# Turning the next tile's tokens in the weighting bank, normalising ahead of the moments, and q/k projections as three fp32r products

### What does this kernel compute?

```python
h = h + L0_attn(layernorm(h))          # WKV recurrence, 16 heads of 8
h = h + L0_ffn(layernorm(h))           # gated SiLU FFN, int8-valued weights, hidden 384
h = h + L1_attn(layernorm(h))          # below
h = h + L1_ffn(layernorm(h))           # 8 experts of 512, gates = logits kept from the 3072nd smallest of all up

def L1_attn(x):                        # x 16 x 256 x 128; 16 heads, latent 32
    c_q, c_kv = x @ W_DQ, x @ W_DKV
    Qc, Qr = heads(c_q @ W_UQ), rope(heads(c_q @ W_QR))        # 8 and 4 channels a head
    Kc, Kr = heads(c_kv @ W_UK), rope(x @ W_KR)                # Kr shared by all heads
    V = heads(c_kv @ W_UV)
    scores = clip(concat(Qc, Qr) @ concat(Kc, Kr).T, -80, 80)  # causal, 256 x 256
    weights = softmax(where(causal, scores, -inf) / sqrt(12))
    return (weights @ V) @ W_O

def L1_ffn(x):
    logits = x @ gate_weight.T
    gates = logits * (logits >= sort(logits.ravel())[3071])
    return sum_e gates[..., e] * (gelu(x @ w1[e].T + b1[e]) @ w2[e].T + b2[e])
```

### Which lines change?

- The next tile's tokens are turned into bank 0, right after the scores of `m = 3`, and copied by ScalarE before its exponentials; only tile 1 is still turned into bank 7 at the end of the step. Weighting at `m = 3` waits for the copy.
- The tokens are kept as a rounded half `axh` (ScalarE), the full `ax` (a second ScalarE copy), and the rest `axl` (a subtraction on GpSimd). The q/k weights are split into `wqk_hi` and `wqk_lo` during set-up on VectorE.
- Each projection half is hi x hi + lo x hi + hi x lo in fp32r, in place of one fp32 product. Values and gate logits stay fp32.
- `normalise` and `add_blocks` stand ahead of `joined_moments` on VectorE; the last causal scores come after the first unmasked ones at every `m`.
- The causal and unmasked parts of `probs` now lie in two contiguous ranges, and the masked quarter has no room in it any more; `axh` and `axl` have 2 x 512 columns each.

```diff
@@ -137,7 +139,9 @@
         xn = sb("xn", [P, 2, TB, C])
         shift = sb("shift", [P, 2, TB])

-        wqkv = sb("wqkv", [P, SIDES * HALVES * P + WIDE])
+        wqk_hi = sb("wqk_hi", [P, SIDES * HALVES * P], R32)
+        wqk_lo = sb("wqk_lo", [P, SIDES * HALVES * P], R32)
...
         used[0] += 2 * P
         xn4 = cut("xn4", TILE, ("p (j c) -> p j c", dict(j=TB)))
+        axh = cut("axh", 2 * TILE, ("p (a t) -> p a t", dict(a=2)), R32)
+        axl = cut("axl", 2 * TILE, ("p (a t) -> p a t", dict(a=2)), R32)
         used[0] = after_experts
         vx = cut("vx", 2 * TB * HEADS * SLOT, ("p (a n q i s) -> p a n q i s", dict(a=2, n=TB, q=HEADS // 2, i=2)))
-        probs = cut("probs", 2 * 2 * 16 * P, ("p (a u q c i t) -> p a u q c i t", dict(a=2, u=2, q=4, c=2, i=2)))
+        probs = cut("probs", 2 * BLOCKS * P, ("p (a n t) -> p a n t", dict(a=2, n=BLOCKS)))
         ot = cut("ot", 2 * SEQS * 2 * T, ("p (a b w t) -> p a b w t", dict(a=2, b=SEQS, w=2)))
         otok = cut("otok", 2 * P, ("p (h d) -> p h d", dict(h=2 * HEADS)))
...
@@ -282,8 +289,12 @@
             return dense[:, n % RING, HALVES * side:HALVES * side + HALVES, :]


+        def value_bank(t):
+            return 7 if t else 0
+
+
         def turn_bank(t):
-            return 7 if t else 0
+            return 7 if t == 1 else 0

...
+            def low_tokens(t, par):
+                pool.wait_ge(a_x, t + 1)
+                if t >= 2:
+                    pool.wait_ge(a_proj, (t - 1) * STEPS)
+                pool.tensor_tensor(axl[:, par, :], ax[:, par, :], axh[:, par, :].bitcast(F32), ALU.subtract).then_inc(ax_lo, 1)

...
@@ -588,7 +610,10 @@
                         own_norm()
                     if live(s) and m % 2 == 0:
                         rotate(s * STEPS + steps_at(m)[1])
-
+                    if m == 3 and live(s + 1):
+                        low_tokens(s + 1, 1 - par)
+
+            low_tokens(0, 0)
             tile_steps(pool, phase3, 1)
...
@@ -690,6 +715,9 @@
                 if t >= 2:
                     act.wait_ge(a_vdone, 2 * (t - 1))
                     act.wait_ge(a_proj, (t - 1) * STEPS)
+                act.activation(axh[:, par, :], ps[:, turn_bank(t), :], ACT.Copy).then_inc(ax_hi, 1)
+                if t >= 2:
+                    act.wait_ge(ax_lo, t - 1)
                 act.activation(ax[:, par, :], ps[:, turn_bank(t), :], ACT.Copy).then_inc(a_x, 1)
...
@@ -751,6 +779,8 @@
                         copy_oT(n)
                     if s == 0 and m >= 2:
                         copy_v(s, par, m - 2)
+                    if m == 3 and s >= 1 and live(s + 1):
+                        turned_tokens(s + 1, 1 - par)
                     if live(s - 1):
                         exp_diagonal(k, 0)
                     if live(s):
@@ -763,8 +793,8 @@
                         copy_v(s, par, m // 2)
                     if m == 3 and s == NT - 1:
                         copy_own()
-                    if m == 3 and live(s + 1):
-                        turned_tokens(s + 1, 1 - par)
+                    if m == 3 and s == 0:
+                        turned_tokens(1, 1)
                     if live(s - 1):
                         exp_diagonal(k, 1)
...
             def combined_weights():
-                kp, vp = 2 * HALVES * P, SIDES * HALVES * P
+                kp = 2 * HALVES * P
                 dve.wait_ge(comb, 1)
-                dve.tensor_copy(wqkv[:, 0:kp], ps[:, 7, :]).then_inc(comb_copied, 1)
+                dve.tensor_copy(wqk_hi[:, 0:kp], ps[:, 7, :]).then_inc(split_ready, 1)
                 dve.wait_ge(comb, 3)
-                dve.tensor_copy(wqkv[:, vp:vp + P], ps[:, 6, T:T + P]).then_inc(comb_copied, 1)
+                dve.tensor_copy(wvals[:, 0:P], ps[:, 6, T:T + P]).then_inc(comb_copied, 1)
+                dve.wait_ge(split_ready, 1)
+                dve.tensor_tensor(wqk_lo[:, 0:kp], ps[:, 7, :], wqk_hi[:, 0:kp].bitcast(F32), ALU.subtract).then_inc(comb_copied, 1)


             def combined_keys():
                 kp, vp = 2 * HALVES * P, SIDES * HALVES * P
                 wk = wts[:, W_KROPE:W_KROPE + HALVES * P]
-                dve.tensor_tensor(wqkv[:, kp:vp], ps[:, 6, 0:HALVES * P], wk, ALU.add).then_inc(comb_copied, 1)
-                dve.tensor_copy(wqkv[:, vp + P:vp + WIDE], vec[:, V_GATE:V_GATE + EXPERTS]).then_inc(g_setup, 1)
+                dve.tensor_tensor(wk, ps[:, 6, 0:HALVES * P], wk, ALU.add).then_inc(comb_copied, 1)
+                dve.wait_ge(comb_copied, 3)
+                dve.tensor_copy(wqk_hi[:, kp:vp], wk).then_inc(split_ready, 1)
+                dve.wait_ge(split_ready, 2)
+                dve.tensor_tensor(wqk_lo[:, kp:vp], wk, wqk_hi[:, kp:vp].bitcast(F32), ALU.subtract).then_inc(split_ready, 1)
+                dve.tensor_copy(wvals[:, P:WIDE], vec[:, V_GATE:V_GATE + EXPERTS]).then_inc(g_setup, 1)
...
@@ -1075,14 +1111,14 @@
                         clip_diagonal(k, 1)
                     if m % 2 and is_seq(n):
                         block_stats(n)
+                    if m % 2 == 0 and is_seq(n):
+                        add_blocks(n)
+                    if m % 2 and is_seq(n + 1):
+                        normalise(n + 1)
                     if m == (1 if s else 0) and live(s + 1):
                         if s >= 1:
                             dve.wait_ge(g_base, s)
                         joined_moments(dve, norms[2], s + 1, 1 - par)
-                    if m % 2 == 0 and is_seq(n):
-                        add_blocks(n)
-                    if m % 2 and is_seq(n + 1):
-                        normalise(n + 1)
...
@@ -1355,15 +1391,18 @@
                 r = s * STEPS + p
                 b, side = p // SIDES, p % SIDES
                 bank = project_bank(r)
-                pe.wait_ge(a_x, s + 1)
+                pe.wait_ge(ax_hi, s + 1)
+                pe.wait_ge(ax_lo, s + 1)
                 if s == 0:
+                    pe.wait_ge(split_ready, 3)
                     pe.wait_ge(f_h, (NT - 1) * FJ + (bank + 1) // 2)
                 else:
                     pe.wait_ge(a_raw, r if r > STEPS else 1)
                 toks = slice(b * T, (b + 1) * T)
                 for half in range(HALVES):
                     o = (HALVES * ((side - 1) % SIDES) + half) * P
-                    mm = pe.matmul(ps[:, bank, half * T:(half + 1) * T], wqkv[:, o:o + P], ax[:, par, toks], start=True, stop=True)
+                    for i, (w, xs) in enumerate(((wqk_hi, axh), (wqk_lo, axh), (wqk_hi, axl))):
+                        mm = pe.matmul(ps[:, bank, half * T:(half + 1) * T], w[:, o:o + P], xs[:, par, toks], start=(i == 0), stop=(i == 2))
                 mm.then_inc(a_proj, 1)
...
@@ -1428,12 +1466,9 @@
                 for _ in causal(0, range(4)):
                     pass
                 causal_last(0)
-                if m == 0:
-                    causal_last(1)
                 unmasked_banks_free(s, m)
                 unmasked_scores((2, 3))
-                if m:
-                    causal_last(1)
+                causal_last(1)
                 pe.wait_ge(a_su, 2 * k + 1)
                 unmasked_scores((0, 1))
...
@@ -1444,8 +1479,8 @@
                     pe.wait_ge(a_raw, STEPS)
                 else:
                     pe.wait_ge(a_ur, k)
-                if m == 0 and live(s):
-                    pe.wait_ge(a_x, s + 1)
+                if m == 0 and s == 1:
+                    pe.wait_ge(a_x, 2)
                 if m % 2 and live(s):
...
@@ -1466,7 +1501,8 @@
                 for i in range(2):
                     for part in range(2):
                         for q in range(4):
-                            p = probs[:, k % 2, 0, q, 1, i, :] if part else probs[:, k % 2, :, q, 0, i, :]
+                            c, u = 4 * q + i, CAUSAL + 2 * q + i
+                            p = probs[:, k % 2, c + 2, :] if part else probs[:, k % 2, c:u + 1:u - c, :]
                             mm = pe.matmul(ps[SLOT * q:SLOT * q + SLOT, 0, part * P:T], vx[:, t % 2, 2 * b + part, 4 * w + q, i, :], p,
...
@@ -1554,6 +1590,9 @@
                     if m % 2 == 0 and is_seq(n):
                         pe.wait_ge(a_ot, k - 1)
                         turn_back(n, 0)
+                    if m == 3 and s >= 1 and live(s + 1):
+                        pe.wait_ge(a_ot, k - 1)
+                        norm_turn(pe, norms[2], s + 1, 1 - par, turn_bank(s + 1))
                     if s == 0 and m == 0:
                         fold_gate_weights()
                     if s == 0 and m >= 2:
@@ -1565,6 +1604,8 @@
                     if 0 <= k - 1 < NT * MACROS:
                         if m % 2 == 0 and is_seq(n):
                             pe.wait_ge(a_oT, n + 1)
+                        if m == 3 and live(s + 1):
+                            pe.wait_ge(a_x, s + 2)
                         weigh(k - 1)
...
@@ -1576,10 +1617,9 @@
                         turn_out(n + 1)
                     if m == 3 and s == NT - 1:
                         turn_own()
```

(29 more changed lines are left out.)

### Where does the old version spend its time?

How to read it: one execution, slowest core, us unless ns; L and a number is a source line. 1 busy time by engine, 2 the same in 40 slices (tenths; PEclk the granted TensorE clock), 3 DMA queues, 4 the chain that set the end, 5 groups by cost and what they waited for, 6 DMA issues and landing times.

```text
span 411.2 us, 8411 instructions; the slowest of 8 cores (409.3 to 411.2 us)
## 1 busy us (share of the span) xinstructions
PE 378.4 (92%) x3071; PEld 258.9 (63%) x3071; DVE 302.6 (74%) x832; ACT 249.3 (61%) x438; POOL 164.9 (40%) x210
## 2 busy tenths in 40 slices
PE   4799999669999989999999999999999889999993
PEld 2577777549888856666767666776677555444441
DVE  3599999688886547787776977767876885677672
ACT  2578777632433458767768667667668774444444
POOL 1366656241120646464565736556374102000003
PEclk9999999978999989999999999999999999999998
DMA  6891000000000000000000000000000000000000
GB/s 169 257 330 55 0 3 0 2 0 0 2 1 2 0 2 2 2 2 2 2 2 2 3 0 2 2 2 2 2 2 2 2 2 2 1 0 1 2 0 26
DMA packets 3752, 9.10 MB, mean 22 GB/s; under 512 B 352, under 2 KB 2144, under 8 KB 3456
## 3 DMA queue, kind: packets, MB, share of 16 engines
q1 hardware_dynamic: 3712, 8.57, 6.9%
HBM read 8.31 MB, written 0.26 MB: 21 GB/s over the span
## 4 chain that ended last, share of the span: by engine, by line
PE 69%; DVE 20%; issue 4%; POOL 2%; ACT 2%; DMA 2%; SPq 0%; DVEq 0%; POOLq 0%; ACTq 0%
PE ps L1398 14%; PE ps L1366 10%; PE ps L1470 9%; PE ps L1513 5%; PE ps L1523 5%; PE ps L1227 4%; PE ps L1228 4%; DVE probs L1024 4%; PE ps L1388 2%; DVE probs L1031 2%; PE ps L1347 2%; DVE search_halves L1171 2%; PE ps L1495 2%; PE ps L393 2%; DVE fh L967 2%
## 5 line engine op out<-in xcount | busy, mean ns | idle before, releaser
L1024 DVE SCALAR_TENSOR_TENSOR probs<-ps,cst 128x1024 f32<-128x1024 f32 x64 | 78.0, 1219 | 31.9 <-PE ps L1398 31.9
L538 POOL TENSOR_TENSOR dense<-dense,cst 128x512 f32<-128x512 f32 x48 | 61.0, 1272 | 85.2 <-ACT dense L793 85.2
L725 ACT ACTIVATE probs<-probs 128x1024 f32<-128x1024 f32 x64 | 67.6, 1056 | 32.0 <-DVE probs L1024 32.0
L1398 PE MATMUL ps<-dense 32*128 32x256 f32 x768 | 69.9, 407 | 4.1 <-DVE otok L1005 2.3
L1398 PEld LDWEIGHTS ps<-dense 32*128 32x128 f32 x768 | 47.9, 187 | 21.4 <-issue 11.6
L1366 PE MATMUL ps<-ax,wqkv 128*128 128x256 f32 x192 | 51.3, 393 | 0.7 <-ACT ax L693 0.7
L1470 PE MATMUL ps<-probs,vx 128*32 128x256 f32 (+1 forms) x1024 | 48.2, 329 | 0.9 <-ACT oT L807 0.9
L1470 PEld LDWEIGHTS ps<-probs,vx 128*32 128x32 f32 x1024 | 28.7, 109 | 22.2 <-issue 5.8
L733 ACT ACTIVATE he<-ps,vec 128x512 f32<-128x512 f32 x32 | 21.9, 687 | 33.1 <-PE ps L1513 33.1
L349 POOL TENSOR_TENSOR rstd<-vareps,minus_half 128x4 f32<-128x4 f32 x24 | 24.4, 1016 | 40.9 <-DVE vareps L335 40.8
L1031 DVE TENSOR_SCALAR probs<-ps 128x1024 f32<-128x1024 f32 x32 | 39.0, 1218 | 0.6 <-PE ps L1398 0.5
(11 more groups left out here) (172 smaller groups left out, 672.4 us busy)
## 6 DMA issues: line engine op xcount, KB each, us to landing
w1s<-w_dram SPq DMA_DIRECT2D x1, 2048.0 KB, 12.4
w2s<-w_dram SPq DMA_DIRECT2D x1, 2048.0 KB, 18.6
fh<-ints_dram SPq DMA_DIRECT2D x1, 576.0 KB, 14.3
x<-x_in SPq DMA_DIRECT2D x2, 256.0 KB, 5.7
wts<-weights_in_dram SPq DMA_DIRECT2D x1, 452.0 KB, 6.4
cst<-consts_dram SPq DMA_DIRECT2D x1, 321.5 KB, 5.5
cst<-consts_dram SPq DMA_DIRECT2D x1, 320.0 KB, 7.2
out_dram<-yout SPq DMA_DIRECT2D x1, 256.0 KB, 2.3
```

Source lines behind the costliest of these rows:

```text
L538: pool.tensor_tensor(slots(r), slots(r), cst[:, at:at + T].unsqueeze(1).broadcast_to([P, HALVES, T]), ALU.mult).then_inc(a_qk, 1)
L725: act.activation(p, p, ACT.Exp, scale=SCALE).then_inc(a_pd, 1)
L1024: dve.scalar_tensor_tensor(probs[:, k % 2, 0, 2 * pair:2 * pair + 2, :, :, :].rearrange("p q c i t -> p (q c i) t"), ps[:, 2 + 2 * pair:4 ...
L1398: yield q, pe.matmul(ps[:, bank(q), cols].rearrange("p (i t) -> p i t", i=2), dense[rows, ring, KEY + j, keys], dense[rows, ring, qs:qs + ...
```

### How long did it take before?

| what | value |
|---|---|
| median of 3 runs | 412.85 us (412.65 to 413.0) |
| profiled execution | 412.96 us |
| span of its slowest core | 411.2 us |
| mean granted TensorE clock, by core | 0.982 to 0.989 |
| TensorE matmul busy | 378.4 us, 92% |
| VectorE, ScalarE, GpSimd busy | 302.6, 249.3, 164.9 us |
| chain that ended last | TensorE 69%, VectorE 20% |
| q/k projections (L1366) | 192 instructions, 51.3 us busy, 10% of the chain |
| weight loads of the projections | 192, mean 191 ns |
| weight loads of the fp32r products (L1227, L1228) | mean 195 to 202 ns |
| a macro step's 24 score instructions (L1398) without a break, in the chain from 237.89 us | 1.89 us |
| rotary product on GpSimd (L538), 128x512 | mean 1272 ns |

### What did the forecast say?

The prediction took the attention phase as TensorE-bound, seven alike tiles of about 24.9 us, each broken once by a VectorE run. Its sum was 412.85 - 6 - 5 - 2.5 + 5 + 1.9 + 0.9 = 407.2 us, range 401.5 to 414.

### Faster or slower?

The edit cost 1.1% of the run time.

The changed kernel takes 417.04 us (median of 4 runs, 416.44 to 418.19) against 412.75 us: ratio 1.0108, 95% interval [1.0084, 1.0131], 4.3 us slower.

The account below looks back on a forecast made before the run.

Parts of the forecast that it names:

- A projection step of six fp32r products takes 0.72 us, 0.15 less than fp32: q/k projections on TensorE: an fp32 step takes 0.87 us; six fp32r products of about 0.12 us would take 0.72.
- The prediction's case for slower: Projections: weight loads (mean 0.2 us) hold 256-column fp32r products; a step takes 1.2 us, kernel about 424 us; slower: chance 0.14.
- This gives 6 us over 48 steps, and the wait for two copies costs 5 us back: Projections: 0.12 us gained per step, minus 6; weighting waits about 0.7 us per tile for ScalarE's two copies, plus 5.
- Normalising ahead of the moments saves 0.75 us a tile: VectorE run that TensorE waits for: moments and variance leave it, minus 0.75 us for each of seven tiles, 5 us.
- The new score order and the freed bank save 0.38 us a tile: Scores after a tile's turn: 2.27 us with the gap against 1.89 elsewhere; 0.38 per tile given back, 2.5 us.
- At the join of the first two tiles: 1.9 us: Once, before the second tile's first projection: a second copy and GpSimd's subtraction stand bare, plus 1.9 us.
- Set-up and the first tile's copy: 0.9 us: Once, at the start: the longer set-up on VectorE and the first tile's extra copy add 0.9 us.

### Why was the prediction wrong?

The prediction was 407.2 us with a range from 401.5 to 414, faster; the kernel took 417.04 us, slower than 412.75 by 4.3 us.

**The main cause.** The split of the q/k projections costs 6.0 us, nearly all of it once, where the second tile's tokens are turned: with one fp32 product in its place and all the rest of the change kept, the kernel took 411.02 us. From the first tile's first projection to the end of weighting at the third macro step of the second tile, core 0 takes 31.9 us with the split (134.96 to 166.86), 25.6 without it (134.72 to 160.27), and 27.2 in the kernel before (134.11 to 161.34). By the timelines of all eight cores, which show the stretch 0.1 us longer, it is 29.3 to 32.1 us with the split, 25.7 to 27.3 without it and 25.7 to 27.4 before. TensorE stands 3.79 us there, since the projection now needs the rest of the tokens, which GpSimd forms behind its rotary products and logits; and after that the granted clock is 0.50, which is 1.2 GHz, for about 13 us on this core. Moving that one subtraction to VectorE gave 414.28 us. Filling the stand with products that nobody reads, with the wait kept in full, gave 415.02 us. There core 0 kept the full clock and took 27.9 us for the stretch (28.0 to 29.3 over the eight cores, by their timelines). So of core 0's 6.3 us (31.9 - 25.6), 4.0 are the clock and 2.3 the longer way to the projection itself. Against the 28.0 us of the three cores that kept the full clock, the clock's part over the eight cores of the changed kernel is 1.3 to 4.1 us.

The Trainium skill, "TensorE: Matmul & The Clock Gate", section "What's actually happening", says that TensorE's clock is gated to half when the engine has been idle and is released by activity. This case's trace agrees: 0.50 after the stand of 3.79 us, 1.00 on the same core where the stand was filled.

Step by step:

- *A projection step of six fp32r products takes 0.72 us, 0.15 less than fp32.* Right: 0.71 us. The prediction's case for slower, weight loads that hold the products of 256 columns, did not come about: the products follow each other every 0.12 us at full clock.
- *This gives 6 us over 48 steps, and the wait for two copies costs 5 us back.* Both terms were too large. Two copies of 0.60 us less one projection of 0.72 leave 0.48 us, not the 0.7 that was counted; the trace shows 0.44 (1.76 - 0.60 - 0.72), and TensorE stood for the full copy 2.8 us in all, six times. The gain is as small: with and without the split a tile takes the same, 24.55 and 24.59 us. Four steps a tile gain 0.15 each. Against that the turn with its step takes 1.76 us instead of 1.45 (+0.31), the next step takes 0.96 instead of 0.86 (+0.1), and the remaining 0.17 is in weighting (+0.07) and the second scores (+0.1). The wait belongs to the split and not to the moved turn: with one copy the fp32 projection of 0.86 us covers it whole.
- *Normalising ahead of the moments saves 0.75 us a tile.* Right in mechanism, mis-sized: from the start of the scores of the second macro step to the end of those of the third it is 7.88 us before (175.21 to 183.09) and 7.44 in the kernel without the split (174.29 to 181.73), so 0.44, the new order of scores included. The chain before went over the 0.75 us on VectorE, but TensorE's scores stood for the normalised values only 2.3 us in all, five times, and a shorter run gives back the stand and not its own length. Once the VectorE run is shorter, TensorE stands for the normalised values inside the scores, which take 2.46 to 2.56 us where an unbroken group takes 1.89.
- *The new score order and the freed bank save 0.38 us a tile.* Wrong in sign: the first group after the turn takes 2.46 us, 0.19 more than its 2.27 before. The turn of the next tokens (0.44 us) used to stand between the turn of the weighted values and these scores and covered part of VectorE's normalisation; with it moved, and with fewer causal scores ahead of the first unmasked ones, the scores meet that wait: in the changed kernel the second twelve of the 24 weight loads begin at 199.49, just after VectorE's normalisation ended at 199.37 (198.95 + 0.42). With this and the term ahead of it, a tile takes 24.59 us without the split where it took 24.89: 0.3 saved, not 1.13.
- *At the join of the first two tiles: 1.9 us.* This term turned a small gain into a loss. It counted the second copy and the subtraction, 1.9 us. It left out the queue ahead of the subtraction on GpSimd (145.14 to 146.45), the normalisation on VectorE before it, which took 2.71 us instead of 1.42, and the clock. In this stretch the split costs 6.3 us on core 0; the longer way to the projection is 2.3 of them, near what was counted, and the clock, which the sum put at nothing, is 4.0.
- *Set-up and the first tile's copy: 0.9 us.* The delay is there, about 1.0 us in set-up on core 0 (9.44 us against 8.41 from VectorE's first mixing weight to the turn of the second tile's tokens in the first stage). But with the split of the key weights moved out of the way, which took the delay off (8.33), the kernel's time fell by only 0.24 us, and the intervals of the two overlap. The share of the query weights' split and of the first tile's copy was not run.

Taken together, all but the split gave 1.8 us instead of the 7.5 that were counted for the VectorE order and the scores, and the split cost 6.0 us instead of 1.8 (minus 6, plus 5, 1.9 and 0.9). So 5.7 us of the miss lie in the gains that did not come and 4.2 in the split. The join made the kernel slower; but even without the split it was only 1.8 us faster than before.

What stays open: 3.3 us lie between the kernel with the subtraction on VectorE (414.28) and the one without the split (411.02). The traces put about 2.1 of it into the same join (27.7 us from 135.88 to 163.57, against 25.6), where the second copy, the slower normalisation and a shorter half-clock stretch remain; no run took these apart. The moved turn, the order on VectorE and the order of scores were only run together, and the split was only taken out of the changed kernel and never put alone into the kernel before.

### What carries over to other kernels?

Where an operand gets a further stage of preparation, look at the pipeline's first join apart from its steady state: there the whole chain of copy, copy, subtraction stands bare, and the engine that does it may have a queue. A stall of TensorE should be priced with the clock after it: here a stand of 3.79 us cost 4.0 us more in granted clock on core 0, and filling it gave back 2.0 us of the kernel's time. A faster group of products gave next to nothing here, since it was also the cover for a wait, so count the cover that it loses. Where the chain goes over another engine's run, look how long TensorE really stands for it: a shorter run can give back little more than that stand.

### What did the runs show of the hardware?

Some VectorE instructions with one tensor input took much longer here while GpSimd ran a two-input one. Normalising a tile, four instructions of 128x128, took 1.42 us in the kernel before, where GpSimd was idle from 140.71 to 141.52 us, and 2.71 us in the changed one, where the faster projections let GpSimd's next rotary products start at 141.78, 0.35 us after the last (141.43). One of the four took 1.30 us, where the shortest took 0.33. Not every instruction was held: the statistics of a tile (L339, L324 before), four instructions of 128x128 with one input, took 0.86 us in both kernels beside the same rotary products. In set-up one VectorE instruction of 32x256 was held as the normalisation was:

```profile
12.88 1.16 POOL L519 TENSOR_TENSOR xTl<-xT,xTh 128x512 fp32r<-128x512 f32 x1 [6.00 <-ACT xT L648]
13.01 1.18 DVE L902 TENSOR_SCALAR hdecay<-cst,ew 32x256 f32<-32x256 f32 x1
```

It took 0.33 us in the kernel before, where it started at 12.75, ahead of GpSimd's subtraction at 12.82; here it ended (14.19) just after that instruction did (14.04). The Trainium skill, "GPSIMD Engine Reference", section "Specifications", says that GpSimd's SBUF interfaces are shared with VectorE, with contention for VectorE instructions in a 2-port mode or with two SBUF inputs. Both readings would fit that if these one-input instructions ran in such a mode, and the statistics did not; no run here shows the modes.
